# Moving the query sums and the next block's grams around the first merge in a blocked delta-rule solve

**Profiler page.** How to read it: one execution, slowest core, us unless ns; L and a number is a source line. 1 busy time by engine, 2 the same in 40 slices (tenths; PEclk the granted TensorE clock), 3 DMA queues, 4 the chain that set the end, 5 groups by cost and what they waited for, 6 DMA issues and landing times. The chain is left out here.

```text
span 2247.5 us, 19259 instructions
## 1 busy us (share of the span) xinstructions
PE 1541.1 (69%) x4770; PEld 915.6 (41%) x4774; DVE 1484.6 (66%) x2921; ACT 759.5 (34%) x1832; POOL 911.1 (41%) x1297
## 2 busy tenths in 40 slices
PE   6657877877667877686678777767677776614435
PEld 2235555542344545352455555423455552400013
DVE  4777677427567777357766773374777763499987
ACT  4532322245322322445223223453223224342223
POOL 1455454003265464014644550042645550019932
PEclk9878978889789888897789888888888788755556
DMA  3000000011000000011000000110000000200000
GB/s 113 31 17 0 1 1 1 1 39 55 19 1 0 1 1 1 19 51 44 0 1 1 1 1 19 36 40 19 1 0 1 1 1 1 70 0 0 0 1 19
DMA packets 11579, 34.04 MB, mean 15 GB/s; under 512 B 1865, under 2 KB 5329, under 8 KB 10449
## 3 DMA queue, kind: packets, MB, share of 16 engines
q1 hardware_dynamic: 11472, 32.84, 4.4%
HBM read 31.78 MB, written 1.05 MB: 15 GB/s over the span
## 5 line engine op out<-in xcount | busy, mean ns | idle before, releaser
L812 DVE SCALAR_TENSOR_TENSOR V<-V,vec 128x512 f32<-128x512 f32 x288 | 269.1, 948 | 103.7 <-ACT V L647 92.0
L382 PE MATMUL psum<-xT,wall 128*128 128x512 f32 x512 | 261.4, 657 | 71.7 <-ACT V L647 48.5
L423 PE MATMUL psum<-KQ,K 128*128 128x256 f32 x640 | 296.7, 582 | 5.4 <-ACT scr L674 4.7
L482 PE MATMUL psum<-scr,VT 128*128 128x128 f32 (+3 forms) x768 | 195.5, 367 | 84.4 <-issue 38.0
L935 DVE TENSOR_TENSOR RP<-RP,psum 128x128 f32<-128x128 f32 (+3 forms) x312 | 114.9, 404 | 178.4 <-PE psum L482 176.4
L423 PEld LDWEIGHTS psum<-KQ,K 128*128 128x128 f32 x640 | 164.1, 285 | 84.7 <-ACT scr L674 32.4
L382 PEld LDWEIGHTS psum<-xT,wall 128*128 128x128 f32 x512 | 102.3, 208 | 217.0 <-issue 104.5
L482 PEld LDWEIGHTS psum<-scr,VT 128*128 128x128 f32 x768 | 122.6, 210 | 143.0 <-issue 93.7
L448 PE MATMUL psum<-cst,V 128*128 128x128 f32 x320 | 89.4, 311 | 123.8 <-DVE V L894 85.9
L1490 POOL TENSOR_TENSOR m_y<-m_y,m_hC 128x1024 f32 x32 | 129.5, 4046 | 99.3 <-DVE m_hC L1467 98.6
L685 ACT COPY VT<-psum 128x128 f32<-128x128 f32 x320 | 79.1, 270 | 268.2 <-PE psum L448 267.3
(11 more groups left out here) (227 smaller groups left out, 3210.0 us busy)
## 6 DMA issues: line engine op xcount, KB each, us to landing
wall<-in_wall SPq DMA_DIRECT2D x32, 512.0 KB, 3.7
wall<-in_wg SPq DMA_DIRECT2D x4, 1024.0 KB, 4.7
wall<-in_wo SPq DMA_DIRECT2D x4, 1024.0 KB, 4.7
x<-in_x SPq DMA_DIRECT2D x1, 1024.0 KB, 5.8
V<-in_xT SPq DMA_DIRECT2D x1, 1024.0 KB, 7.3
f_w<-in_w1T SPq DMA_DIRECT2D x1, 1024.0 KB, 5.6
f_w<-in_w2T SPq DMA_DIRECT2D x1, 1024.0 KB, 7.7
f_w<-in_w3T SPq DMA_DIRECT2D x1, 1024.0 KB, 10.2
```

The source lines that it names most:

```text
L382: mm = pe.matmul(PJ[j % 4][:, :], wall[:, hl % HALF, mat, kt, :], xc[:, kt, :], start=(kt == 0), stop=(kt == KT - 1))
L423: pe.matmul(out, kk, qq, start=True, stop=True).then_inc(q["gram_done"], 1)
L482: pe.matmul(out, VT[:, s % RV, :], rhs, start=True, stop=True, skip_group_check=True)\
L812: ins = dve.scalar_tensor_tensor(out=cv[i % 2], in0=raw[i % 2][:, B * k:B * k + CW], scalar=vec[:, g, hl, TAPS * mat + k:TAPS * mat + k + ...
```

**Starting point.**

| | kernel before |
|---|---|
| median of 3 runs | 2254.79 us |
| the profiled execution | 2249.31 us |
| its span | 2247.5 us |
| mean granted TensorE clock | 0.809 |
| TensorE (PE) busy | 1541.1 us, 69% |
| VectorE (DVE) busy | 1484.6 us, 66% |
| ScalarE (ACT) busy | 759.5 us, 34% |
| GpSimd (POOL) busy | 911.1 us, 41% |

**Task.**

```python
def step(St, inp):
    kt, qt, vt, at, bt = inp
    Sk = jnp.einsum('bhij,bhj->bhi', St, kt)
    err = Sk - vt
    Sn = at[..., None] * St - (bt[..., None] * err)[..., None] * kt[:, :, None, :]
    ot = jnp.einsum('bhij,bhj->bhi', Sn, qt)
    return (Sn, ot)
_, outs = jax.lax.scan(step, S0, (k, q, v, a, beta))   # time first
```

**Change tried.** On TensorE the query sums of block n - 1 are issued ahead of block n's first turn (and the last block's behind the loop), where before those of block n were issued behind the outputs of n - 1. The keys gram and the block gram of n + 1 move from ahead of the first turn to behind the outputs of n - 1. On ScalarE the copy of the keys gram (`nearest`) moves behind the first turn's copy and the outputs' copy. The programs of VectorE and GpSimd stay as they are.

```diff
@@ pe_round
             if n + 1 < N8:
                 for j in AHEAD[n]:
                     gram(GRAM[("merge", j)])
-                gram(GRAM[("keys", n + 1)])
-                gram(GRAM[("block", n + 1)])
+            if n:
+                queries(n - 1)
             s = STEP[(8 * n + 4, 4, 0)]
             turn(s)
             merge(s)
             if n:
                 out(n - 1)
-            queries(n)
+            if n + 1 < N8:
+                gram(GRAM[("keys", n + 1)])
+                gram(GRAM[("block", n + 1)])
             if n + 1 < N8:
                 mid = 8 * (n + 1)
                 m = lowbit(mid)
@@
                     for i in range(ng):
                         merge(s0 + i)
+        queries(N8 - 1)
         out(N8 - 1)
         wait("merged", len(STEPS))
         wait("o_ready", N8)
@@ act_round
         for n in range(N8):
             if n + 1 < N8:
                 grams_out(AHEAD[n])
-                nearest(n + 1)
             turn_out(STEP[(8 * n + 4, 4, 0)])
             if n:
                 outputs(n - 1)
             if n + 1 < N8:
+                nearest(n + 1)
                 mid = 8 * (n + 1)
                 m = lowbit(mid)
                 ng = groups(m)
```

**Estimate beforehand.** The prediction took the solve to be bound by a ring of hand-overs among TensorE, VectorE and GpSimd's pending outputs. A loss of some 2.5 us a block, 150 us over 60 blocks, gave 2395 us, range 2315 to 2450.

**Outcome.** The edit cost 11.5% of the run time.

The changed kernel takes 2512.93 us (median, 2511.56 to 2517.23), the kernel before 2254.53 us in the same comparison: a ratio of 1.1149, 95% interval 1.1129 to 1.1168. It is 258 us slower.

What follows compares the result with a forecast made beforehand.

Steps and rivals of the forecast that it cites:

- Step 1: Before, GpSimd's 9.9 us chain from query products to pending outputs has only 1.4 us of slack before VectorE needs it.
- Step 2: Sums behind merges and grams: GpSimd starts near 292.7 instead of 289.8, so the second half solve starts 1.5 us late.
- Step 3: Next block, wider merge: pending outputs end at 326.6 where the half solve started at 321.43; both blocks lose about 5 us.
- Step 4: The two blocks' loss, some 2.5 us a block, carried over 60 blocks in 4 rounds: 150 us.
- GpSimd's later start: GpSimd's query products, waiting for the late sums, start near 292.7 instead of 289.8; pending outputs end near 302.6.
- Step 5: Between V ready and the turn TensorE no longer does outputs and sums: a gain of about 3 us a block.
- Less overlap of VectorE and GpSimd: GpSimd's moved work no longer overlaps VectorE's first half solve; counted only in part, no size given.
- The way to the other side: GpSimd's late start costs nothing, VectorE's solve and earlier turn win 1.5 us a block: about 2165 us; chance of faster 0.08.

**Why the direction was right and the size wrong.**

The forecast was 2395 us, range 2315 to 2450: a loss of 2.5 us in each of 60 blocks, 150 us, added to 2254.8. (That sum gives 2405; no reason was given for the 10 us less.) Measured were 2512.9 us, a loss of 258.

**The main cause.** GpSimd works in order, and in its program the query products of a block stand ahead of decays, rescale, masks and the pending outputs of the next block. The change made the query sums, which release those query products, wait on TensorE behind the merges and the next grams. So the pending outputs, which VectorE's second half solve needs, came last in every block: VectorE waited for them 62 times and 397.7 us, where it had waited 8 times and 8.9 us. With TensorE's changed order kept and only GpSimd's query products moved behind the pending outputs, the kernel took 2260.3 us instead of 2512.9, against 2249.1 for the kernel before in that comparison. With the sums put back and the grams left where the change put them it took 2291.4 us, with the grams put back and the sums left late 2512.0 us. The sums' place, together with GpSimd's order, is the cause; the grams' place is a small one of 42 us that showed only with the sums early. (The Trainium skill's page "PSUM — Partial Sum Buffer", section "Engine vs sequencer instructions", calls GpSimd's queue strictly first in, first out. The trace agrees: GpSimd sat idle for 9.05 us ahead of its query products, with decays, masks and pending outputs behind them.)

**Step 1, GpSimd's chain had 1.4 us of slack before: right.** Over all blocks of the kernel before, the second half starts 1.37 us (median) after the pending outputs, under 0.5 us after them in 12 of 62. One of GpSimd's products made twice, 0.7 us, cost 5.4 us in the kernel before and 40.4 us in the changed one.

**Step 2, the late sums make the second half late, by 1.5 us in a block with an 8-wide merge: right in kind, too small.** In the block that was read it is 2.3 us: from V (the solved values of a block, ready) to the second half of the next 14.83 us before, 17.11 after. GpSimd's start was put 6.4 us behind V and is 7.4 (322.91 to 330.35). Turn and merges were put at 1.8 us, where the trace of before already had 2.45 from the turn to the grams (289.54 to 291.99) and the one of after has 3.3 (322.97 to 326.26): TensorE comes out of an idle stretch of 4.3 us, and six merges take 1.65 us where they took 0.94. Over the two blocks the granted clock is 0.73, before 0.76. And the second half, now always started beside GpSimd's key products, takes 2.8 us to V (364.54 to 367.35) where it took 2.4 (321.43 to 323.80).

**Step 3, the next block, whose merge is 16 wide: nearly right there.** It was to add 3.7 us more (5.2 in both blocks together) and added 4.2 (from one second half to the next 20.3 us before, 24.5 after).

**Step 4, two blocks carried to all, 2.5 us a block and 150 us: wrong.** From V to V these two blocks added 6.9 us (37.5 to 44.4), 3.5 each, and they are among the cheap ones: the four solves together added 262 us. Of the 112 us that 150 is short of this, about 58 come from the two blocks being put at 2.5 us each and not 3.5, and about 54 from carrying them to all.

**The term that was too small is GpSimd's later start.** It was put at 2.9 us, everything behind it as long as before. Means over 60 blocks, where V is ready once its last scaling has ended:

| stretch | before, us | after, us |
|---|---|---|
| V ready to the start of GpSimd's query products | 0.9 | 11.2 |
| from there to the end of the pending outputs | 13.0 | 8.3 |
| from there to the start of VectorE's second half | 1.5 | 0.1 |
| start of the second half to V ready | 3.0 | 3.2 |
| sum | 18.4 | 22.9 |

The start moved by 10.3 us. Some of it came back, because GpSimd before also sat idle inside its stretch (1.8 us in a block with an 8-wide merge, more in wider ones) and after hardly does (0.3). With the slack used up and 0.2 us more in the second half, 4.5 us a block stay. By the width of the merge, from one second half to the next (counted up to the start of each round's last second half and not to its last V4, and so 270 us in all):

| width of the merge | blocks | before, us | after, us | added to each, us | added in all, us |
|---|---|---|---|---|---|
| 8 | 32 | 15.0 | 19.3 | 4.3 | 137.8 |
| 16 | 16 | 18.9 | 24.2 | 5.4 | 85.8 |
| 32 | 8 | 22.8 | 26.7 | 4.0 | 31.7 |
| 64 | 4 | 34.9 | 38.5 | 3.6 | 14.5 |

The 8-wide block that was read added 2.7 us by this measure, the class 4.3. Two things made it unlike the rest. GpSimd was late there already before: its query products started 4.0 us behind V's first instruction (285.8 to 289.8), and 7.9 after the change, while the medians of all 60 are 2.7 and 10.2. Its start moved by 3.9 us, the median by 7.5. And GpSimd's rescale between the late products and the pending outputs was short, 2.38 us, where one of 128x2048 takes 4.55 (at 327.42 in the kernel before). The eight 8-wide blocks with a rescale of 128x2048 or wider there added 5.9 to 7.4 us each; the four in the same places of their rounds without any added 3.8 to 5.0. That the rescale makes this difference is read from these blocks; no run changed it alone.

**Step 5, TensorE saves about 3 us a block between V and the turn: wrong.** Two readings went wrong. The 3.2 us between V and the turn were those of the block in view: as a mean over 60 blocks they are 1.2. And in the kernel with GpSimd's query products moved behind the pending outputs, where the gain could have shown, it did not come. The sums left that place, and grams of the same 640 columns, which had stood ahead of the turn of the first half, took it. There the turn starts 3.23 us behind V in that block, before it was 3.24, and 1.2 us in the mean in both. What looks like a saving in the changed kernel, a turn 0.1 us behind V, is TensorE with nothing left to do.

**Less overlap of VectorE and GpSimd, which the sum counted only in part, is real.** VectorE's busy time fell from 1484.6 to 1319.4 us. It fell on a stretch in which VectorE then waits for GpSimd, so it bought nothing there.

**The way to the other side**, VectorE and the earlier turn running ahead by more than GpSimd comes late, did not come: in no block of the changed kernel does the second half start more than 0.5 us after the pending outputs.

**The lower clock is mostly a consequence.** The granted clock fell from 0.809 to 0.763 of full speed, but TensorE's same order with GpSimd's query products moved has 0.806. And the changed kernel with one GpSimd product made twice is 40 us slower at 0.767.

**What to carry to other kernels.**

Before moving a producer in one engine's order, find its consumer in the other engines' orders, and list what stands behind that consumer: all of it moves too, needed early or not. A move behind a wait is safe only up to the slack of that whole chain, which one read of the timeline gives (here 1.4 us a block, against query products that started 3.9 us later behind V in the block that was read, and 10.3 in the mean). And when work is moved out of a gap, see what is moved into it: 640 columns for 640 columns gain nothing. To scale up from blocks, take means over each class of block, not a pair that happens to be in view: of V to the turn, the block in view had 3.2 us and the mean 1.2.

**What the runs showed of the hardware.**

A VectorE instruction with two SBUF operands took nearly as long as the long GpSimd instruction that had started just before it. In the kernel with only GpSimd's query products moved behind the pending outputs:

```profile
293.42 2.44 POOL L1145 TENSOR_TENSOR RP<-RP,tot 128x1024 f32<-128x1024 f32 x1
293.64 2.33 DVE L887 TENSOR_TENSOR PD<-scr,W 128x96 f32<-128x96 f32 x1
```

In the changed kernel the same VectorE instruction, alone, took 0.26 us:

```profile
326.38 0.26 DVE L887 TENSOR_TENSOR PD<-scr,W 128x96 f32<-128x96 f32 x1
```

The Trainium skill's page "SBUF — State Buffer", section "Who interferes with whom", says that the port pair which VectorE and GpSimd share is an exclusive lock, and that a VectorE instruction with two SBUF inputs contends with a GpSimd one that reads SBUF. These rows agree: 2.33 us beside a GpSimd instruction of 2.44, 0.26 alone. It works both ways for a schedule: the change made the first half solve of the block in view shorter, 2.3 us (325.59 to 327.93) where it was 5.6 (291.58 to 297.20), by leaving GpSimd idle beside it, and lost more by that idleness.
